# Turned attention blocks by way of a scratch tensor in HBM, in place of twelve moves and four copies within SBUF

**Profile.** The page is one execution under the profiler, slowest core; times in us unless marked ns, Lnnn a source line. Parts: engine busy times, 40 slices in busy tenths (PEclk is TensorE's granted clock), DMA queues, the critical chain, the costliest instruction groups (busy, mean ns, idle before and its releaser), DMA issues.

```text
span 528.6 us, 9402 instructions
## 1 busy us (share of the span) xinstructions
PE 504.0 (95%) x3127; PEld 446.5 (84%) x3127; DVE 408.5 (77%) x995; ACT 307.8 (58%) x738; POOL 249.7 (47%) x323
## 2 busy tenths in 40 slices
PE   8999999999999998999999999999999999999962
PEld 7888999898888786899789889889889889999851
DVE  2767786855745877888978978988988898677897
ACT  2446424654445455776767667666676667655552
POOL 2236043433646254546545645645645665512234
PEclk9999999999999988999999999999999999999995
DMA  8900000000100002333332333332332332000002
GB/s 286 351 13 1 1 0 1 1 1 1 53 9 1 0 22 52 74 59 52 74 60 51 74 58 54 71 61 40 84 59 40 73 70 40 9 0 2 1 0 79
DMA packets 83935, 26.15 MB, mean 49 GB/s; under 512 B 73008, under 2 KB 79280, under 8 KB 83888
## 3 DMA queue, kind: packets, MB, share of 16 engines
q1 hardware_dynamic: 82800, 24.51, 21.0%
q10 hardware_dynamic: 1088, 1.05, 0.6%
HBM read 15.88 MB, written 1.05 MB: 32 GB/s over the span
## 4 chain that ended last, share of the span: by engine, by line
PE 74%; DVE 14%; ACT 4%; issue 3%; POOL 2%; DMA 2%; SPq 0%; DVEq 0%; ACTq 0%
PE bank L372 18%; PE bank L373 18%; PE bank L374 17%; PE bank L651 3%; PE bank L652 3%; PE bank L650 3%; PE bank L588 3%; PE bank L589 3%; PE bank L661 2%; DVE SM L1414 2%; ACT PR L900 2%; DVE W_hi L1344 2%; DMA Wv_sb<-wv 2%; DVE WO_hi L1353 1%; PE bank L599 1%
## 5 line engine op out<-in xcount | busy, mean ns | idle before, releaser
L900 ACT ACTIVATE PR<-SM,nmax 128x128 f32<-128x128 f32 (+3 forms) x128 | 71.8, 561 | 67.7 <-DVE nmax L1414 66.9
L1414 DVE CUSTOM_DVE_ANT_0 SM<-bank,causal 128x128 f32<-128x128 f32 (+3 forms) x128 | 61.0, 481 | 16.0 <-issue 11.1
L1095 POOL TENSOR_TENSOR PT_lo<-MV,PT_hi 128x384 fp32r<-128x384 f32 (+1 forms) x50 | 57.3, 1169 | 33.7 <-ACT PT_hi L921 33.7
L1040 POOL TENSOR_TENSOR E_lo<-E,E_hi 128x512 fp32r<-128x512 f32 x24 | 31.1, 1299 | 54.8 <-ACT E_hi L824 47.8
L1079 POOL TENSOR_TENSOR PR<-PR,rec 128x128 f32<-128x128 f32 x32 | 14.6, 457 | 83.9 <-DVE rec L1421 83.9
L372 PE MATMUL bank<-XT_hi,W_hi 128*128 128x512 f32 x128 | 52.4, 410 | 0.1
L374 PE MATMUL bank<-XT_hi,W_lo 128*128 128x512 f32 x128 | 51.4, 401 | 0.0
L373 PE MATMUL bank<-XT_lo,W_hi 128*128 128x512 f32 x128 | 51.3, 401 | 0.0
L650 PE MATMUL bank<-K_hi,Q_hi 128*128 128x128 f32 (+3 forms) x128 | 44.0, 344 | 2.3 <-DVE nmax L1414 2.2
L373 PE MATMUL bank<-PT_lo,V_hi 128*128 128x128 f32 (+3 forms) x130 | 41.6, 320 | 0.0
L374 PE MATMUL bank<-PT_hi,V_lo 128*128 128x128 f32 (+3 forms) x130 | 41.6, 320 | 0.0
(11 more groups left out here) (170 smaller groups left out, 1694.1 us busy)
## 6 DMA issues: line engine op xcount, KB each, us to landing
MV<-BT SPq DMA_DIRECT2D x300, 28.0 KB, 1.9
stage<-pack SPq DMA_DIRECT2D x32, 256.0 KB, 3.7
X<-x SPq DMA_DIRECT2D x2, 512.0 KB, 8.6
wraw<-wupT SPq DMA_DIRECT2D x1, 1024.0 KB, 10.9
wraw<-wgateT SPq DMA_DIRECT2D x1, 1024.0 KB, 12.8
wraw<-wdownT SPq DMA_DIRECT2D x1, 1024.0 KB, 14.9
Wq_sb<-wq ACTq DMA_DIRECT2D x3, 256.0 KB, 5.1
Wk_sb<-wk SPq DMA_DIRECT2D x3, 256.0 KB, 4.5
```

Source lines behind the costliest of these rows:

```text
L900: act.activation(PR[:, c, 0:(c + 1) * P], SM[:, c % 2, 0:(c + 1) * P], ACT.Exp, bias=nmax1[:, c:c + 1], scale=-1.0, accum_out=sum1[:, c:c ...
L1040: pool.tensor_tensor(E0_lo[:, m, :], E0[:, m, :], E0_hi[:, m, :], ALU.subtract).then_inc(e0_lo, 1)
L1095: pool.tensor_tensor(PT_lo[w % 2][:, 0:c + 1, c * P:(c + 1) * P], MV[w % 2][:, moved_blocks(c), :], PT_hi[w % 2][:, 0:c + 1, c * P:(c + 1) ...
L1414: dve.tensor_tensor_reduce(SM[:, c % 2, 0:n], bank[2 + c % 2][:, 0:n], causal[:, SEQ - n:SEQ], 1.0, HIGHEST, ALU.add, ALU.min, nmax1[:, c: ...
```

**Starting point.**

| what | before |
|---|---|
| median of 3 runs | 529.59 us (526.72 to 530.42) |
| the profiled execution | 530.77 us, span 528.6 us |
| TensorE busy | 504.0 us, 95% |
| VectorE, ScalarE, GpSimd busy | 77%, 58%, 47% |
| the chain that ended last | TensorE 74%, VectorE 14%, ScalarE 4% |
| DMA | 83,935 packets, 26.15 MB; under 512 B 73,008 |
| a weight load of 256 KB, issue to landing | 3.7 us median |

**Computes.**

```python
x = x + L0_attn(layernorm(x))
x = x + L0_ffn(layernorm(x))
# L1 attention, for each of 16 heads:
scores = einsum('bqhe,bkhe->bhqk', q, k) / sqrt(128)
scores = where(causal, scores, -100000.0)
attn   = softmax(scores, axis=-1)
z      = einsum('bkhe,bhqk->bqhe', v, attn)
out    = einsum('bqhe,hed->bqd', z, W_O) + b_O
x = x + out
x = x + L1_ffn(layernorm(x))   # int8 linear
```

**Patch.** The seven turned blocks are now laid out in BT by the home quarter of the partitions. SyncE stores them to a scratch tensor in HBM, in two parts (c = 2, then c = 3), waits until both have landed, and loads each quarter of the home partitions with one transfer, in runs of 896 bytes. The twelve moves within SBUF and the four diagonal copies are gone. Readers of MV regroup its columns.

```diff
-                sp.wait_ge(bt_done, 2 * moved_windows(w + 1))
+                for n, c in enumerate((2, 3)):
+                    sp.wait_ge(bt_done, 2 * moved_windows(w) + n + 1)
+                    sp.dma_start(turned_dram[w % 2][:, :, moved_blocks(c), :],
+                                 BT[w % 2][:, :, moved_blocks(c), :]).then_inc(stored[w % 2], 16)
+                sp.wait_ge(stored[w % 2], STORES * ((w - FIRST_MOVED) // 2 + 1))
                 if w >= FIRST_MOVED + 2:
                     sp.wait_ge(mv_lo, 2 * moved_windows(w - 1))
-                for i, j in SP_MOVES:
-                    sp.dma_start(MV[w % 2][j * QUAD:(j + 1) * QUAD, :, i * QUAD:(i + 1) * QUAD],
-                                 BT[w % 2][i * QUAD:(i + 1) * QUAD, :, j * QUAD:(j + 1) * QUAD]
+                for j in range(CT):
+                    sp.dma_start(MV[w % 2][j * QUAD:(j + 1) * QUAD],
+                                 turned_dram[w % 2].rearrange("(i r) j b c -> j r i b c", i=CT)[j]
                                  ).then_inc(moved[w % 2], 16)
...
-        STEADY_ACT = (steps("W2 T0 T1 S0 C2 C3 Q0 S1 S2 K1 D0 D1 B0 S3"),
+        STEADY_ACT = (steps("W2 T0 T1 S0 C2 C3 Q0 S1 S2 K1 B0 S3"),
...
-        STEADY_DVE = (steps("S0 U3 W2 T0 T1 S1 S2 Q0 O0 K1 R0 D2 D3 S3 B0 R1 U2"),
+        STEADY_DVE = (steps("S0 U3 W2 T0 T1 S1 S2 Q0 O0 K1 R0 S3 B0 R1 U2"),
...
-                act.copy(PT_hi[w % 2][:, 0:c + 1, c * P:(c + 1) * P], MV[w % 2][:, moved_blocks(c), :]).then_inc(mv_hi, 1)
+                act.copy(by_quad(PT_hi[w % 2], c), moved_part(w, c)).then_inc(mv_hi, 1)
...
-                dve.transpose(BT[w % 2][:, moved_blocks(c), :],
-                              PR[:, c, 0:(c + 1) * P].rearrange("p (j q) -> p j q", q=P)).then_inc(bt_done, 1)
+                dve.transpose(BT[w % 2][:, :, moved_blocks(c), :].rearrange("p j b c -> p b j c"),
+                              PR[:, c, 0:(c + 1) * P].rearrange("p (b j c) -> p b j c", j=CT, c=QUAD)).then_inc(bt_done, 1)
```

More of the change, by code:

```diff
@@ L37 @@
 FFN_STEPS = HALVES * ECH
-QUAD = P // 4
+QUAD = P // CT
 MOVED = 7
-MOVES = 16 * 12
+STORES = 16 * 2
+LOADS = 16 * CT
 H1 = 16
@@ L136, in build @@
         memb = ExitStack()
-        BT = [sb(f"BT{i}", [P, MOVED, P], F32, memb) for i in range(2)]
-        MV = [sb(f"MV{i}", [P, MOVED, P], F32, memb) for i in range(2)]
+        BT = [sb(f"BT{i}", [P, CT, MOVED, QUAD], F32, memb) for i in range(2)]
+        MV = [sb(f"MV{i}", [P, CT, MOVED, QUAD], F32, memb) for i in range(2)]
         memb.close()
@@ L179, in build @@
         WO_lo = [WO_lo0, sb("WO_lo1", [P, 2, D], F32R)]
+        turned_dram = nc.dram_tensor("turned_dram", (2, P, CT, MOVED, QUAD), F32, kind="Internal").ap()
         bank = [ctx.enter_context(nc.psum_tensor(f"bank{i}", [P, 512], F32)) for i in range(8)]
@@ L219, in build @@
         bt_done = sem("bt_done")
+        stored = [sem(f"stored{i}") for i in range(2)]
         moved = [sem(f"moved{i}") for i in range(2)]
-        mv_diag, mv_turned, mv_hi, mv_lo = sem("mv_diag"), sem("mv_turned"), sem("mv_hi"), sem("mv_lo")
+        mv_hi, mv_lo = sem("mv_hi"), sem("mv_lo")
         z_psum, z_hi, z_free = sem("z_psum"), sem("z_hi"), sem("z_free")
@@ L244, in build @@
                      steps("T0 T1 S0 Q0 S1 O0 S2 K1 S3 B0 V2"))
-        STEADY_ACT = (steps("W2 T0 T1 S0 C2 C3 Q0 S1 S2 K1 D0 D1 B0 S3"),
-                      steps("W2 T0 T1 S0 C2 C3 Q0 S1 S2 K1 D0 D1 B0 S3"))
-        STEADY_DVE = (steps("S0 U3 W2 T0 T1 S1 S2 Q0 O0 K1 R0 D2 D3 S3 B0 R1 U2"),
-                      steps("S0 U3 W2 T0 T1 S1 S2 Q0 O0 K1 R0 D2 D3 S3 B0 R1 U2"))
+        STEADY_ACT = (steps("W2 T0 T1 S0 C2 C3 Q0 S1 S2 K1 B0 S3"),
+                      steps("W2 T0 T1 S0 C2 C3 Q0 S1 S2 K1 B0 S3"))
+        STEADY_DVE = (steps("S0 U3 W2 T0 T1 S1 S2 Q0 O0 K1 R0 S3 B0 R1 U2"),
+                      steps("S0 U3 W2 T0 T1 S1 S2 Q0 O0 K1 R0 S3 B0 R1 U2"))
         EVEN_PE = steps("T0 T1 S0 O0 T2 T3 S1 Q0 S2 O1 K1 A0 S3 V2")
@@ L265, in build @@
             0: EVEN_ACT,
-            1: steps("W2 S0 T0 T1 S1 Q0 D0 S2 D1 K1 S3"),
+            1: steps("W2 S0 T0 T1 S1 Q0 S2 K1 S3"),
             WINDOWS - 6: steps("W2 T0 T1 S0 C2 C3 S1 T2 Q0 S2 T3 K1 B0 S3 A0"),
@@ L274, in build @@
             0: steps("T0 T1 S0 W2 T2 T3 S1 Q0 S2 R0 K1 S3 A0 R1 U2"),
-            1: steps("S0 U3 W2 T0 T1 S1 Q0 D2 S2 R0 K1 D3 S3 R1 U2"),
-            LAST_MOVED: steps("S0 U3 W2 T0 T1 S1 S2 Q0 O0 K1 R0 D2 D3 S3 B0 R1"),
+            1: steps("S0 U3 W2 T0 T1 S1 Q0 S2 R0 K1 S3 R1 U2"),
+            LAST_MOVED: steps("S0 U3 W2 T0 T1 S1 S2 Q0 O0 K1 R0 S3 B0 R1"),
             WINDOWS - 6: steps("S0 W2 T0 T1 O0 S1 T2 Q0 S2 T3 R0 K1 B0 S3 R1 A0"),
@@ L307, in by_dma, with moved_part, by_quad @@
             return FIRST_MOVED <= w <= LAST_MOVED
-        SP_MOVES = tuple((i, j) for j in range(CT) for i in range(CT) if i != j)
         def moved_blocks(c):
             return slice(0, CT) if c == CT - 1 else slice(CT, MOVED)
+        def moved_part(w, c):
+            return MV[w % 2][:, :, moved_blocks(c), :].rearrange("p i b c -> p b i c")
+        def by_quad(tile, c):
+            return tile[:, 0:c + 1, c * P:(c + 1) * P].rearrange("p b (i q) -> p b i q", i=CT)
         def moved_windows(w):
@@ L906, in probs_hi @@
                          bank[4 + c % 2][:, 0:(c + 1) * P].rearrange("p (j q) -> p j q", q=P)).then_inc(pt_hi, 1)
[L908 to L915, removed]
             def moved_hi(w, c):
                 if c == 2:
-                    act.wait_ge(moved[w % 2], MOVES * ((w - FIRST_MOVED) // 2 + 1))
-                    act.wait_ge(mv_turned, 2 * moved_windows(w + 1))
-                act.copy(PT_hi[w % 2][:, 0:c + 1, c * P:(c + 1) * P], MV[w % 2][:, moved_blocks(c), :]).then_inc(mv_hi, 1)
+                    act.wait_ge(moved[w % 2], LOADS * ((w - FIRST_MOVED) // 2 + 1))
+                act.copy(by_quad(PT_hi[w % 2], c), moved_part(w, c)).then_inc(mv_hi, 1)
             def z_high(w):
@@ L979, in window @@
                         moved_hi(w - 1, c)
-                    elif kind == "D":
-                        keep_diagonal(w, c)
                     elif kind == "A":
@@ L1094, in moved_low @@
                     pool.wait_ge(mv_hi, 2 * moved_windows(w) + c - 1)
-                    pool.tensor_tensor(PT_lo[w % 2][:, 0:c + 1, c * P:(c + 1) * P], MV[w % 2][:, moved_blocks(c), :],
-                                       PT_hi[w % 2][:, 0:c + 1, c * P:(c + 1) * P], ALU.subtract).then_inc(mv_lo, 1)
+                    pool.tensor_tensor(by_quad(PT_lo[w % 2], c), moved_part(w, c), by_quad(PT_hi[w % 2], c),
+                                       ALU.subtract).then_inc(mv_lo, 1)
             def window(w):
@@ L1432, in turn_blocks @@
                     if w >= FIRST_MOVED + 2:
-                        dve.wait_ge(moved[w % 2], MOVES * ((w - FIRST_MOVED) // 2))
-                        dve.wait_ge(mv_diag, 2 * moved_windows(w - 1))
-                dve.transpose(BT[w % 2][:, moved_blocks(c), :],
-                              PR[:, c, 0:(c + 1) * P].rearrange("p (j q) -> p j q", q=P)).then_inc(bt_done, 1)
[L1438 to L1445, removed]
+                        dve.wait_ge(moved[w % 2], LOADS * ((w - FIRST_MOVED) // 2))
+                dve.transpose(BT[w % 2][:, :, moved_blocks(c), :].rearrange("p j b c -> p b j c"),
+                              PR[:, c, 0:(c + 1) * P].rearrange("p (b j c) -> p b j c", j=CT, c=QUAD)).then_inc(bt_done, 1)
             def z_low(w):
@@ L1549, in window @@
                             load_a(PAIR_OF[(w + 3) // 2], 1)
-                    elif kind == "D":
-                        turn_diagonal(w, c)
                     elif kind == "U":
```

**Outcome.** Run time went down by 1.4%.

The changed kernel takes 520.4 us (520.34 to 522.2, 4 runs) against 528.33 us for the kernel before in the same series (526.72 to 530.42, 4 runs): a ratio of 0.9856, 95% interval 0.9809 to 0.9903. It is about 8 us faster, where 2 us were forecast, and 520.4 lies under the range given.

The account below looks back on a forecast made before the run. TensorE, nearly full, was taken as the bound, with only its waits to save: 529.6 us less 2 us for VectorE's copies and 0 for regrouped reads, forecast as 527.5 us, 8 times in 10 between 523.5 and 533.

Parts of the forecast that it names:

- What bounds: Where the change acts TensorE is nearly full, 253.10 of 260 us busy; only what shortens its waits counts.
- VectorE's share: VectorE's two copies precede the last row maximum; up to 0.7 us sooner per window, about 2 of 4.4 us back.
- The ceiling: TensorE's recorded waits in that stretch are small; nothing done on other engines can give back more than about 6 us.
- ScalarE's copies off the path: ScalarE loses 50 copies over 25 heads, 18.5 us; it has idle time, so most is off the path.
- The landing: Store, wait, load takes 8 to 9 us against about 9.2 before; blocks come home about the same or sooner.
- The way to slower: Late-landing stores make ScalarE hold exponentials back some 0.3 us in each of 25 windows: 537 us; slower by over 1%: 0.17.
- The regrouped reads: Regrouped reads of the copies, the subtractions and the transpose keep their elements; counted as 0.

**Why the prediction was wrong.**

**The main cause.** The kernel became faster because VectorE no longer makes two copies of 0.35 us in each of 25 heads. With these two copies alone left out of the kernel before, it fell from 527.71 to 522.57 us (ratio 0.9905, 0.9878 to 0.9932). With these two alone put back into the changed kernel, it took 527.0 us where the changed kernel takes 520.4 (in different series; the ratios to the kernel before are 0.9967 and 0.9856). ScalarE's two copies did nothing either way that the times resolve: 521.58 us with them put back, a ratio of 0.9996 with them left out. In the traces VectorE's lateness reaches TensorE behind a cast of weights that GpSimd holds up.

**What bounds: right.** TensorE's work set the pace of the stage, and only its waits could be saved.

**VectorE's share: the step that failed.** The prediction said that most of VectorE's 17.3 us of copies lay in idle time, and counted half of the 4.4 us that matmuls waited for row maxima and normalised rows: 2 us. The term measured 5.1 us with these copies left out of the kernel before and 6.6 us with them put back into the changed one (5.9 us by the ratios). The prediction was right on the engine and on the kind of wait, and wrong on the path.

Its path was this: a head's scores lie in four tiles, c = 0 to 3, each with a row maximum; the copies stand ahead of the last one (c = 3), so each window, the 10 us or so of one head, was to get that one a little sooner. In the traces TensorE waits for a row maximum about once in four windows only, and at the score tile of c = 3, which needs the second row maximum (c = 1) of the same head. Ahead of that one VectorE casts weights that have come from HBM. The timeline of the kernel before shows one free cast and one that started under a GpSimd subtraction, and what came of it:

```profile
325.98 0.40 DVE L1344 CAST W_hi<-stage 128x512 fp32r<-128x512 f32 x1
...
330.74 2.27 POOL L1095 TENSOR_TENSOR PT_lo<-MV,PT_hi 128x384 fp32r<-128x384 f32 x2 [0.68 <-ACT PT_hi L921]
...
331.84 1.46 DVE L1344 CAST W_hi<-stage 128x512 fp32r<-128x512 f32 x1
...
333.03 0.39 PE L374 MATMUL bank<-XT_hi,W_lo 128*128 128x512 f32 x1
333.22 0.41 DVE L1414 CUSTOM_DVE_ANT_0 SM<-bank,causal 128x256 f32<-128x256 f32 x1
...
333.69 0.19 PEld L650 LDWEIGHTS bank<-K_hi,Q_hi 128*128 128x128 f32 x1 [0.70 <-DVE nmax L1414]
333.69 0.50 PE L650 MATMUL bank<-K_hi,Q_hi 128*128 128x512 f32 x1 [0.27 <-DVE nmax L1414]
```

And the same cast of the changed kernel in the window that answers to it, where no wait of TensorE for a row maximum follows:

```profile
323.82 2.26 POOL L1097 TENSOR_TENSOR PT_lo<-MV,PT_hi 128x384 fp32r<-128x384 f32 x2
...
325.62 0.75 DVE L1346 CAST W_hi<-stage 128x512 fp32r<-128x512 f32 x1
```

In both, the subtractions end (333.01 and 326.08) and the cast is done 0.29 us later (333.30 and 326.37); it took 0.71 us longer before than after. Before, the subtractions began 1.10 us ahead of the cast, after GpSimd had waited 0.68 us for ScalarE's high parts of the blocks; in the changed kernel 1.80 us ahead, with no such wait.

This holds beyond the one window. In the traces of the two kernels and of the five runs that put copies back or leave them out, from the first subtraction on a moved block to the last, 23 such casts took 0.88 to 1.50 us, and behind each of them the weight load of the score tile waited 0.27 to 0.96 us for the row maximum; 24 took 0.55 to 0.79 us, and behind none did it wait. The first cast is a long one in all seven traces. Of the other 16 long ones, 15 are in the three traces with VectorE's copies and one is in the four without. Over the stage (195 to 455 us, where the change acts) the 14 casts of this kind, free ones among them, are these, first of before, then of the changed kernel, then with VectorE's copies put back, then of the kernel before without VectorE's copies (busy us, mean ns):

```profile
L1344 DVE CAST W_hi<-stage 128x512 fp32r<-128x512 f32 x14 | 12.4, 884 | 0.0
```

```profile
L1346 DVE CAST W_hi<-stage 128x512 fp32r<-128x512 f32 x14 | 8.6, 612 | 0.0
```

```profile
L1347 DVE CAST W_hi<-stage 128x512 fp32r<-128x512 f32 x14 | 12.0, 855 | 0.0
```

```profile
L1346 DVE CAST W_hi<-stage 128x512 fp32r<-128x512 f32 x14 | 9.1, 650 | 0.0
```

They are slow where VectorE makes the copies, on either road, and fast where it does not. That makes 3.8 us more of VectorE's time saved, on top of the copies' 17. No run moved the casts alone, so how much of the 8 us passes through them is not shown.

The Trainium skill says, in SBUF — State Buffer, section "Who interferes with whom", that a VectorE cast or copy in its two-port mode and a GpSimd instruction hold one shared pair of ports in turn, and that the later one fully blocks. By that, the cast waits for the whole instruction in its way; the traces agree, with 0.40 us for the free cast and 1.46 us for the blocked one; no run shows which mode the cast was in.

**The ceiling: too low.** The prediction took the matmuls' recorded waits, about 6 us in the stage, as all that could come back, and the low end of its range, 523.5 us, is what that leaves of its 529.6. The kernel gained 7.9 us (5.1 to 10.1 by the interval of the ratio). The matmuls' waits are too small a measure: the weight loads of the same engine waited 15.7 us in that stage before and 6.7 after, 9.0 us less. The lines above show why the truth lies between the two rows. The matmul at 333.69 has a recorded wait of 0.27 us and its weight load one of 0.70 us; it starts 0.66 us after the matmul ahead of it, where the matmuls before that one start 0.23 us apart, so 0.43 us were lost. The matmul ahead counts as busy for 0.39 us, which hides the difference. So the busy share of 253.10 of 260 us left less to see than there was to gain. TensorE's busy time fell by 7.3 us, from 504.0 to 496.7, with the same 3127 matmuls; a part of that is the clock, which was 0.983 over the whole profiled execution before and 0.988 after (some 2.8 us, estimated from the two).

**ScalarE's copies off the path: right.** Their 18.5 us fell into idle time; ScalarE's wait for Z's matmuls takes up the difference (22.3 us with the copies in the changed kernel, 35.3 without).

**The landing: a little better than estimated, and worth little.** The prediction had 8 to 9 us from turned block to last byte, about as long as the moves, and saw no sign of ScalarE's wait for the moves among TensorE's waits. In one window of the changed kernel, the block is turned at 324.59, the loads are issued until 328.95 and land 2.5 us later: 6.9 us. ScalarE's wait fell from 13.4 to 0.3 us, but with the moves kept and the copies gone ScalarE still waited 14.3 us for them and the kernel took 523.15 us. What the road adds is a small part: with VectorE's copies back, the new road is at a ratio of 0.9967 (0.9947 to 0.9987) to before, about 1.7 us; with VectorE's copies gone the new road, with ScalarE's copies in it, took 521.58 us and the old one, without them, 523.15 in the same series. In the trace of before the moves' lateness did reach TensorE: five weight loads of TensorE that wait 0.30 to 0.71 us, with no releaser named, start 0.07 us after a subtraction of GpSimd on moved blocks that had itself come behind a wait of ScalarE for the moves. One of them:

```profile
311.39 1.04 ACT L921 CAST PT_hi<-MV 128x384 fp32r<-128x384 f32 x2 [2.18 <-DMA MV<-BT]
311.99 2.28 POOL L1095 TENSOR_TENSOR PT_lo<-MV,PT_hi 128x384 fp32r<-128x384 f32 x2 [3.13 <-ACT PT_hi L921]
...
314.34 0.19 PEld L372 LDWEIGHTS bank<-PT_hi,V_hi 128*128 128x128 f32 x1 [0.69 <-issue]
```

There is none after 215 us on the new road with VectorE's copies back, and none on the old road without any copies, though that one is the slower by 1.6 us. So what the road itself gives back is not explained by these waits alone, and stays open.

**The way to slower did not come, but it lies near.** ScalarE held up by late blocks would have cost 0.3 us in each window. In the changed kernel it waited once, for 0.3 us; with each load cut in three it waited 48.1 us and the kernel took 547.34 us.

**The regrouped reads: right at 0.** GpSimd's subtractions took 1169 ns before and 1158 after, the transposes 645 and 644, ScalarE's casts 561 and 557.

**The clock is not the cause.** TensorE's granted clock fell to 1.2 GHz for a short while twice in the profiled execution of before (a mean of 0.66 between 185 and 190 us, and again between 205 and 210 us, the second time right after two waits of 0.92 and 0.50 us) and not there in that of the changed kernel. But with VectorE's copies put back into the changed kernel the clock was 0.989 over the whole profiled execution, where it was 0.988 without them, with a mean of 1.00 between 180 and 480 us, and that execution took 527.36 us. The kernel before without VectorE's copies has one such fall (0.67 between 205 and 210 us) and took 522.74 us in that very execution.

**What to carry to other kernels.**

Where TensorE seems full, read the waits of its weight loads beside those of its matmuls before setting a ceiling on what another engine's work can give back; here they were 15.7 against 5.8 us, and the one wait taken apart here lay between its two records. On an engine that works 86% of a stage in strict order, a small copy can cost more than the place in which it stands suggests: look at which later steps it shifts, and what they run into on other engines. The same copies on ScalarE, which waits behind them, cost nothing that the times resolve: test each half by itself. With each load cut in three, one round of store, wait and load took 8.9 us of SyncE's time in a window of 10 us, and the kernel took 547.34 us: such a chain on one queue needs room in the window for its issues and its landing. This is read from that run's timeline and was not tried further.

**What the runs showed of the hardware.**

- A 128 x 512 cast of VectorE took 0.40 us alone and 1.46 us when it began under GpSimd's subtraction; in two windows it ended 0.29 us after that subtraction. One that began 0.75 us after the first of GpSimd's two subtractions (the changed kernel with VectorE's copies back) took 0.55 us, and the two subtractions took 2.46 us in place of 2.27.
- Stores of 256 KB to HBM in 512-byte runs landed in a median 2.6 us, those of 192 KB in 384-byte runs in 2.4 us, and loads of 112 KB in 896-byte runs in 2.5 us; twelve moves within SBUF of 28 KB each landed in 1.9 us. A round through HBM was not slower here than twelve moves within SBUF (6.9 us in one window against an estimated 9.2), since the issues of the moves alone took about 7.3 us (twelve of 0.608 us, the median).
- The changed kernel moved 14.3 MB more (40.46 against 26.15) in 31,202 fewer packets, and of the groups of instructions that stand on both pages none has a mean more than 1 ns longer after.
